# Last two groups normalised on ScalarE, tail transposes and gates in pairs, identity products in the lead, second routing weights half a visit later

**Profiler page.** How to read it: one execution, slowest core, us unless ns; L and a number is a source line. 1 busy time by engine, 2 the same in 40 slices (tenths; PEclk the granted TensorE clock), 3 DMA queues, 4 the chain that set the end, 5 groups by cost and what they waited for, 6 DMA issues and landing times.

```text
span 450.1 us, 9986 instructions
## 1 busy us (share of the span) xinstructions
PE 428.8 (95%) x3662; PEld 172.0 (38%) x3662; DVE 393.8 (88%) x516; ACT 361.5 (80%) x561; POOL 159.3 (35%) x320
## 2 busy tenths in 40 slices
PE   8797999999999999999999999999999999989996
PEld 8543222222222222222222222222254475755663
DVE  4799899999999999999999999999964589787574
ACT  1774798989989899888999989989877585777782
POOL 5872776131331221421212112122125146745420
PEclk9998899999999999999999999999998799999999
DMA  5134011202112032130212212120000043426443
GB/s 159 30 46 68 4 27 22 38 10 39 22 26 34 13 39 41 27 51 16 38 37 30 30 17 39 19 31 8 6 7 5 1 164 123 123 79 194 123 149 90
DMA packets 26314, 22.77 MB, mean 51 GB/s; under 512 B 8804, under 2 KB 21130, under 8 KB 26266
## 3 DMA queue, kind: packets, MB, share of 16 engines
q1 hardware_dynamic: 23178, 20.99, 21.6%
q0 software_dynamic: 2528, 0.43, 0.6%
q10 hardware_dynamic: 560, 0.72, 0.5%
HBM read 13.33 MB, written 1.11 MB: 32 GB/s over the span
## 4 chain that ended last, share of the span: by engine, by line
DVE 56%; PE 31%; POOL 4%; issue 4%; ACT 2%; DMA 1%; DVEq 0%; ACTq 0%; POOLq 0%
DVE tile_max L782 49%; PE ps L1111 7%; PE ps L1201 5%; PE ps L1097 4%; PE ps L1177 4%; PE ps L1187 3%; PE ps L1079 3%; DVE xn L775 1%; DVE neg_max L789 1%; DMA x_sb<-in_L_attn_qkv_dram 1%; POOL rstd L418 1%; PE ps L1025 1%; DVE stats L760 1%; DVE h2T L852 1%; ACT probs L662 1%
## 5 line engine op out<-in xcount | busy, mean ns | idle before, releaser
L782 DVE TENSOR_REDUCE tile_max<-ps 128x2 f32<-128x1024 f32 x256 | 295.7, 1216 | 7.8 <-PE ps L1079 7.7
L662 ACT ACTIVATE probs<-ps 128x1024 f32<-128x1024 f32 x341 | 265.0, 808 | 41.1 <-PE ps L1097 36.3
L1111 PE MATMUL ps<-probs,VS 128*9 128x256 f32 x2048 | 144.8, 386 | 0.0
L1097 PE MATMUL ps<-QS,KS 51*128 51x512 bf16 x512 | 137.3, 389 | 1.5 <-ACT probs L662 0.7
L1079 PE MATMUL ps<-KS,QS 48*128 48x512 bf16 x512 | 119.3, 388 | 10.3 <-DVE tile_max L782 4.9
L1111 PEld LDWEIGHTS ps<-probs,VS 128*9 128x9 f32 x2048 | 39.6, 90 | 80.3 <-issue 52.4
L447 POOL DMA_DIRECT2D QS<-max_rows x64 | 35.6, 557 | 82.5 <-ACT max_rows L639 82.5
L1097 PEld LDWEIGHTS ps<-QS,KS 51*128 51x128 bf16 x512 | 34.0, 94 | 66.5 <-issue 34.4
L1079 PEld LDWEIGHTS ps<-KS,QS 48*128 48x128 bf16 x512 | 25.6, 93 | 77.8 <-DVE tile_max L782 48.7
L437 POOL TENSOR_TENSOR max_parts<-neg_max,zeros 128x8 bf16<-128x8 f32 x32 | 6.3, 196 | 119.3 <-DVE neg_max L789 119.2
L844 DVE TENSOR_TENSOR h_parts<-h1T,h_parts 128x512 fp32r<-128x512 f32 x32 | 23.0, 723 | 17.7 <-ACT h_parts L700 17.7
(11 more groups left out here) (134 smaller groups left out, 346.6 us busy)
## 6 DMA issues: line engine op xcount, KB each, us to landing
q_parts<-cw_rows_dram SPq DMA_DIRECT2D x16, 512.0 KB, 4.1
w<-in_L_ffn_w_dram SPq DMA_DIRECT2D x32, 64.0 KB, 3.1
attnT<-o_sb SPq DMA_DIRECT2D x126, 8.0 KB
KS<-k_parts SPq DMA_DIRECT2D x30, 48.0 KB
QS<-q_parts SPq DMA_DIRECT2D x30, 48.0 KB
x_sb<-in_L_attn_qkv_dram SPq DMA_DIRECT2D x4, 256.0 KB, 5.3
QS<-max_rows POOLq DMA_DIRECT2D x64, 3.0 KB, 1.8
w3s<-in_L_ffn_w_dram SPq DMA_DIRECT2D x16, 64.0 KB, 1.9
```

The costliest lines, as they stand in the source:

```text
L662: nc.scalar.activation(probs[:, first % NH:first % NH + wide, :], ps[:, bank:bank + wide, :], ACT.Exp, scale=SCALE).then_inc(probs_rdy, wide)
L782: nc.vector.tensor_reduce(tile_max[:, (i // KT) % 4, i % KT, :], ps[:, bank:bank + 2, :], AX.X, ALU.max).then_inc(tile_done, 1)
L1097: mm(ps[:, ST0 + h % 3, :], KS[r:r + ROWS, slot, kt * P:(kt + 1) * P], QS[r:r + ROWS, slot, half * HALF:(half + 1) * HALF], start=True, st ...
L1111: ins = mm(ps[c * 32:c * 32 + D + 1, AV, 0:QW], VS[:, 2 * n + a, kt, 0:D + 1], probs[:, (2 * i + a) % NH, q * QW:(q + 1) * QW], start=(kt ...
```

**Old kernel.**

| what | before |
|---|---|
| time, median of 3 runs | 452.74 us (450.9 to 453.35) |
| the profiled execution's own time; its span | 452.0 us; 450.1 us |
| mean granted clock of TensorE | 0.981 |
| busy: TensorE, VectorE, ScalarE, GpSimd | 95%, 88%, 80%, 35% of the span |
| chain that ended last: VectorE, TensorE | 56%, 31% of the span |

**Task.**

```python
sa, ca, ga, sb, cb, gb = (mod[:, 0], mod[:, 1], mod[:, 2], mod[:, 3], mod[:, 4], mod[:, 5])
...
h = _layernorm(x, axis=-1) * (1 + ca) + sa
x = x + ga * _L0_attn_ref(h, L0_attn_w_in, L0_attn_b_in, L0_attn_w_out, L0_attn_b_out)
h = _layernorm(x, axis=-1) * (1 + cb) + sb
x = x + gb * _L0_ffn_ref(h, L0_ffn_gate_w, ...)
...
# the feed-forward part
probs = jax.nn.softmax(x @ gate_w.T + gate_b, axis=-1)
_, topi = jax.lax.top_k(probs, K)
onehot = jax.nn.one_hot(topi, E, dtype=probs.dtype)
cw = jnp.einsum('bske,bsk->bse', onehot, probs[..., :K])
for e in range(E):
    h = jax.nn.relu(x @ w1[e] + b1[e])
    h = jax.nn.relu(h @ w2[e] + b2[e])
    h = h @ w3[e] + b3[e]
    out = out + cw[..., e:e + 1] * h
```

**Modification.**

1. In the lead, three products of the identity with itself follow each of the last three score tiles (i = 15 to 17), written to bank `ST0` before it is first used, and three more follow the first key scores of the first turn. The first `attend` step moves from its former place to place 5 of the list.
2. In the tail, the four transposes and the four gate products of each of the first two groups are issued two by two, with attention work between.
3. The normalisation of the last two groups moves from VectorE (`ln_norm`) to ScalarE (`normal_rows`), and GpSimd works out the shift, minus mean times rstd, after each rstd (`shift_of`).
4. In visit 7 the transposes of the second entry's routing weights move from the first half to the second, and ScalarE's copies of them with it.

```diff
@@ -237,14 +237,14 @@
 
         def attend_places():
 
-            places, waiting, since = {}, [], 0
+            places, waiting, since = {5: [0]}, [], 0
             for place in range(7 * TURNS):
                 since += 1
                 j, slot = divmod(place, 7)
                 waiting += {0: [3 * j - LAG, 3 * j - LAG + 1], 3: [3 * j - LAG + 2]}.get(slot, [])
                 while waiting and (waiting[0] % KT or since >= REST):
                     i = waiting.pop(0)
-                    if 0 <= i < STEPS:
+                    if 0 < i < STEPS:
                         places.setdefault(place, []).append(i)
                         if i % KT == KT - 1:
                             since = 0
@@ -550,10 +550,19 @@
             for g in range(GB):
                 split_rows(g)
             last_rows()
+            def shift_of(g):
+
+                at = slice((g - GB) * GT, (g - GB + 1) * GT)
+                link(nc.gpsimd.tensor_scalar(mean_rstd[:, at], mv[:, tiles(g), 0], -1.0, None, ALU.mult))
+                pool.wait_ge(ln_rstd, G + g + 1)
+                nc.gpsimd.tensor_tensor(mean_rstd[:, at], mean_rstd[:, at], rstd[:, tiles(g)], ALU.mult).then_inc(shift_rdy, 1)
+
             split_weights(3)
             rstd_of(GB, G)
+            shift_of(GB)
             split_weights(4)
             rstd_of(GB + 1, G)
+            shift_of(GB + 1)
             for v in range(5, VISITS):
                 split_weights(v)
                 scale_last(v - 1)
@@ -612,21 +621,21 @@
                 middle_part(n // 2, n % 2)
                 if n + 2 < 2 * GB:
                     upper_part((n + 2) // 2, n % 2)
-            def normal_rows(g):
-
-                act.wait_ge(shift_rdy, 1)
-                act.wait_ge(xnT_mm, g - 1)
+            def normal_rows(g, src, done):
+
+                act.wait_ge(shift_rdy, 1 if not done else g)
+                act.wait_ge(xnT_mm, done + g - 1)
                 for t in range(GT):
                     at = g * GT + t
-                    ins = nc.scalar.activation(xn[:, g % 2, t, :], x_sb[:, at, :], ACT.Identity,
+                    ins = nc.scalar.activation(xn[:, g % 2, t, :], src[:, at, :], ACT.Identity,
                                                bias=mean_rstd[:, at - GB * GT:at - GB * GT + 1], scale=rstd[:, at:at + 1])
                 ins.then_inc(xn_rdy, 1)
 
-            normal_rows(GB)
+            normal_rows(GB, x_sb, 0)
             act.wait_ge(mod_mm, 3)
             nc.scalar.copy(g_raw[:, :, :, :], ps[:, AV, :].rearrange("p (m b e) -> p m b e", m=2, b=B)).then_inc(gates_raw, 1)
             modulate(GB, 0, GATE, 0, 1)
-            normal_rows(GB + 1)
+            normal_rows(GB + 1, x_sb, 0)
             v_by_heads(0)
             modulate(GB + 1, 0, AV, 0, 1)
             for n in range(2 * GB):
@@ -725,11 +734,13 @@
                 hidden2(s, 0)
                 if s == 5:
                     route_exponent(1)
-                if s == 7:
-                    gate_columns(1)
                 if s + 1 < VISITS:
                     hidden1(s + 1, 1)
                 hidden2(s, 1)
+                if s == 7:
+                    gate_columns(1)
+                if s in (1, 2):
+                    normal_rows(GB + s - 1, x2, G)
                 if s == 2:
                     modulate(GB, G, free_bank(GB), 3, 4)
                 if s == 3:
@@ -964,12 +975,8 @@
                     route_second(1)
                 if s + 1 < VISITS:
                     split_h1(s + 1, 1)
-                if s == 1:
-                    ln_norm(x2, GB, G)
                 if s >= 1:
                     weigh(s - 1, 1)
-                if s == 2:
-                    ln_norm(x2, GB + 1, G)
                 if s == 4:
                     route_logits(1)
                 if s == 5:
@@ -989,10 +996,10 @@
         def _(pe):
             mm, tr = nc.tensor.matmul, nc.tensor.transpose
 
-            def keep_busy(times):
+            def keep_busy(times, bank=0):
 
                 for _ in range(times):
-                    mm(ps[:, 0, 0:P], ident[:, :], ident[:, :], start=True, stop=True)
+                    mm(ps[:, bank, 0:P], ident[:, :], ident[:, :], start=True, stop=True)
 
             def modulation(parts, bank):
                 for m in parts:
@@ -1006,13 +1013,14 @@
             modulation(range(2), GATE)
             keep_busy(5)
 
-            def xn_transposes(g, done, bank):
+            def xn_transposes(g, done, bank, some=range(GT)):
                 pe.wait_ge(xn_rdy, done + g + 1)
                 if g >= 2 and done:
                     pe.wait_ge(hT_rdy, done + g - 1)
-                for t in range(GT):
+                for t in some:
                     ins = tr(ps[:, bank, t * P:(t + 1) * P], xn[:, g % 2, t, :], ident[:, :])
-                ins.then_inc(xnT_mm, 1)
+                if t == GT - 1:
+                    ins.then_inc(xnT_mm, 1)
 
             def project_qk(g, *which):
                 pe.wait_ge(hT_rdy, g + 1)
@@ -1137,6 +1145,10 @@
                     project_v(2 * i - 13)
                 if i == 13:
                     value_bias()
+                if i == 15:
+                    pe.wait_ge(q_hi, G)
+                if i >= 15:
+                    keep_busy(3, ST0)
             pe.wait_ge(v_rdy, G)
             pe.wait_ge(stacks_set, 2)
             pe.wait_ge(bvo_rdy, 1)
@@ -1158,13 +1170,14 @@
                              start=True, stop=True)
                 ins.then_inc(y_mm, 1)
 
-            def gate(g):
+            def gate(g, some=range(GT)):
                 pe.wait_ge(hT_rdy, G + g + 1)
-                for t in range(g * GT, (g + 1) * GT):
+                for t in (g * GT + n for n in some):
                     at = t % KT * NX
                     ins = mm(ps[:, GATES[g // GB], at:at + NX], hT[:, t * P:(t + 1) * P], gate_wT[:, :],
                              start=True, stop=True)
-                ins.then_inc(gate_mm, 1)
+                if t == g * GT + GT - 1:
+                    ins.then_inc(gate_mm, 1)
 
             def first_layer(v, j):
 
@@ -1225,6 +1238,8 @@
                 if 2 * j < CLUSTERS:
                     key_scores(6 * j)
                     key_scores(6 * j + 1)
+                if j == 0:
+                    keep_busy(3, AV)
                 attends(j, 0)
                 if 2 * j < CLUSTERS - 1:
                     key_scores(6 * j + 2)
@@ -1239,24 +1254,28 @@
                 if j == TAIL + 1:
                     project_out(1)
                 if j == TAIL + 2:
-                    xn_transposes(0, G, 0)
+                    xn_transposes(0, G, 0, (0, 1))
                 if j == TAIL + 3:
-                    gate(0)
+                    gate(0, (0, 1))
                 if j == TAIL + 4:
                     first_layer(0, 0)
                 attends(j, 2)
                 if 2 * j + 1 < CLUSTERS:
                     key_scores(6 * j + 3)
                     key_scores(6 * j + 4)
+                if j == TAIL + 2:
+                    xn_transposes(0, G, 0, (2, 3))
+                if j == TAIL + 3:
+                    gate(0, (2, 3))
                 attends(j, 3)
                 if AHEAD + 3 * j + 1 < STEPS:
                     row_scores(AHEAD + 3 * j + 1, 1)
                 if j == TAIL:
                     spread_sums(1)
                 if j == TAIL + 2:
-                    xn_transposes(1, G, 1)
+                    xn_transposes(1, G, 1, (0, 1))
                 if j == TAIL + 3:
-                    gate(1)
+                    gate(1, (0, 1))
                 if j == TAIL + 4:
                     first_layer(0, 1)
                 attends(j, 4)
@@ -1265,6 +1284,10 @@
                 attends(j, 5)
                 if j == TAIL:
                     project_out(0)
+                if j == TAIL + 2:
+                    xn_transposes(1, G, 1, (2, 3))
+                if j == TAIL + 3:
+                    gate(1, (2, 3))
                 if AHEAD + 3 * j + 2 < STEPS:
                     row_scores(AHEAD + 3 * j + 2, 0)
                 attends(j, 6)
@@ -1293,7 +1316,7 @@
                     if (s, j) == (4, 0):
                         gate(GB)
                         gate(GB + 1)
-                    if (s, j) == (7, 0):
+                    if (s, j) == (7, 1):
                         gate_transposes(1)
                     if (s, j) == (NX + BEHIND, 1):
                         turn_back(0)
```

**Forecast.** The prediction took VectorE to set the time in the rounds, TensorE in the attention's tail and the expert visits. It summed 452.7 - 1.5 - 1.5 - 1.3 - 0.2 to about 448.2 us, range 444.0 to 453.0 us.

**Effect.** Run time went up by 0.99%.

The changed kernel took 455.51 us (median of 6 executions, 454.65 to 458.11) and the kernel before 452.05 us beside it (6 executions, 449.17 to 457.18). The ratio is 1.0099, with an interval of 1.0054 to 1.0144: slower by about 1%, where 448.2 us had been forecast. The ratios here leave out executions that lay far above the fastest of their kernel, so a ratio need not equal that of the medians.

What follows compares the result with a forecast made beforehand.

Steps and rivals of the forecast that it cites:

- Both terms of the expert visits: Expert visits: -1.3 us from later transposes of the routing weights, -0.2 us from ScalarE normalising the last groups.
- the term of the lead: Lead: identity products mostly fill TensorE's idle time; if they hold the clock, nearly VectorE's whole 1.67 us gap goes: -1.5 us.
- the term of the tail: Tail: gates interleaved in pairs have an even chance to hold the clock or shorten its low stretch: -1.5 us on average.
- ScalarE's normalisation: Expert visits: ScalarE waits for GpSimd's shift, then normalises ahead of its next hidden layers, giving back about its gain: -0.2 us.
- the later routing weights: Visit 7: later transposes let the other half visit cover TensorE's 1.3 us wait for the routing weights: -1.3 us.
- The weights did land in time for the last layer: Visit 8: the later weights still land before its last layer needs them; no size given.
- The step that failed: Lead: with the clock held, VectorE's list sets what follows, so nearly its whole 1.67 us gap goes: -1.5 us.
- The 4 us: Tail: full clock about halves the work there, but VectorE's routing chain of about 7 us caps the gain at about 4 us.
- The way to slower that the prediction named: Lead, tail: clock still falls, later and longer; visits: ScalarE's shift wait delays them; about 455 us. Slower by over 0.5%: 0.12.

**Why the prediction was wrong.**

The forecast was 448.2 us, 4.5 us faster, from four terms: -1.5 us in the lead, -1.5 us in the tail, -1.3 us for the routing weights and -0.2 us for the normalisation. The kernel became 3.0 to 3.5 us slower by the medians (455.51 against 452.05 us, and 455.99 against 452.98 us when both were measured again). Both terms of the expert visits had the wrong sign, the term of the lead came out at about a fifth of its size, and the term of the tail cannot be told from falls of the clock that come and go without the change.

**The main cause is the expert visits.** From the first transpose of the routing weights to the end they took 91.51 to 91.55 us in five traces with the old visits and 92.5 to 93.8 us in five traces with the new ones: 1.0 to 2.3 us longer, where 1.5 us shorter had been forecast. Two parts of the change act there.

The first is ScalarE's normalisation. The prediction had it that the normalisation, moved from VectorE to ScalarE, gives back about as much as it wins: -0.2 us. ScalarE takes its list in order, and the last group's rows need the shift (minus mean times rstd) from GpSimd, which comes after that group's rstd. The timeline of ScalarE in the changed kernel:

```profile
375.94 0.69 ACT L716 ACTIVATE k_parts<-ps,b2T 128x512 f32<-128x512 f32 x1
379.35 1.65 ACT L630 ACTIVATE xn<-x_sb,mean_rstd,rstd 128x128 f32<-128x128 f32 x4 [2.72 <-POOL mean_rstd L558]
380.90 0.76 ACT L585 ACTIVATE hT<-ps,modT 128x512 f32<-128x512 f32 x1
```

It stood for 2.72 us, and the next hidden layers stood behind it. TensorE's wait for the rows rose from 0.84 to 1.26 us, and the gates of the last two groups began 25.95 instead of 25.28 us after the first routing transpose (25.95 to 25.98 us in the five traces with the new visits, 25.23 to 25.28 us in the five with the old). VectorE did gain the time, and spent it waiting, up to 5.0 us at once, for ScalarE's hidden layers. With VectorE normalising again and all else as changed, the gates began at 25.29 us and the visits took 91.97 us: so of the 1.0 us of the first trace this part is about 0.6 us.

The second is the later routing weights. The prediction had it that issuing their transposes in the other half of visit 7 would cover a wait of 1.3 us on TensorE: -1.3 us. The wait was real, but it is VectorE that was late: its routing chain, which ends with `cw`, stands ahead of the remainder (`h_parts`) that the next second layer needs, so TensorE waited 1.35 us there instead. VectorE's timeline in the changed kernel:

```profile
402.90 0.22 DVE L948 TENSOR_TENSOR cw<-r_b,pr 128x64 f32<-128x64 f32 x1
403.05 0.68 DVE L855 TENSOR_TENSOR h_parts<-h1T,h_parts 128x512 fp32r<-128x512 f32 x1
```

And the move had a cost that was not looked for. SyncE's list first stores the routing weights, then loads the rows of the next visits, then the raw weights of later experts. Its queue in the third repeated trace of the kernel before, and in the changed kernel:

```profile
400.79 0.30 SPq L377 DMA_DIRECT2D cw_rows_dram<-attnT  x1
402.56 0.33 SPq L379 DMA_DIRECT2D q_parts<-cw_rows_dram  x1
402.94 0.90 SPq L339 DMA_DIRECT2D w<-in_L_ffn_w_dram  x2
```

```profile
407.22 0.30 SPq L377 DMA_DIRECT2D cw_rows_dram<-attnT  x1
409.01 0.33 SPq L379 DMA_DIRECT2D q_parts<-cw_rows_dram  x1
409.38 0.91 SPq L339 DMA_DIRECT2D w<-in_L_ffn_w_dram  x2
```

Counted from the first routing transpose (356.99 and 360.36 us) the weights are asked for at 45.95 and 49.02 us, 3.1 us later (with VectorE normalising it is 48.25 us, so 0.8 us of the delay come with the normalisation). GpSimd then waited for them for 5.34 us instead of 2.53 us:

```profile
406.78 0.98 POOL L492 TENSOR_TENSOR w_parts<-w,zeros 128x256 fp32r<-128x256 f32 x1 [2.53 <-DMA w<-in_L_ffn_w_dram]
```

```profile
413.37 0.80 POOL L492 TENSOR_TENSOR w_parts<-w,zeros 128x256 fp32r<-128x256 f32 x1 [5.34 <-DMA w<-in_L_ffn_w_dram]
```

TensorE's weight load then waited 0.7 us for GpSimd's split. With VectorE normalising, the later routing weights are the only part of the change left in the visits, and these took 0.45 us longer than before (91.97 against 91.52 us). In the repeated trace of the changed kernel TensorE waited 1.11 us for that split, and the visits took 93.77 us. The part was not undone by itself; its share rests on that difference and on these rows. The weights did land in time for the last layer, as the prediction had it: no engine waits for their rows in the changed kernel's waits from 355 us on.

**The lead** was forecast at -1.5 us: identity products fill TensorE's idle time, hold the clock, and VectorE's gap of 1.67 us goes. They did hold it: in all five traces with them the clock was at 1.00 when they began and stayed there to the end of the lead, and in all six without them it fell between 37 and 47 us. The step that failed is that this frees VectorE. The three products put in at each of four places take 0.94 us by the timeline and do not all fall into idle time: TensorE's transpose of the second maxima came 3.2 us after their join instead of 1.9 us (45.28 to 48.51 us, before 40.98 to 42.88 us), GpSimd's list stood behind it, and VectorE waited 0.90 and 0.54 us, nearly the whole of the gap again. The join and the transpose on the timelines of the kernel before and of the changed kernel:

```profile
40.98 0.17 DVE L789 TENSOR_REDUCE neg_max<-tile_max 128x8 f32<-128x16 f32 x1
...
42.88 0.28 PE L1085 MATMUL ps<-ident_bf,max_parts 128*24 128x128 bf16 x1
```

```profile
45.28 0.17 DVE L800 TENSOR_REDUCE neg_max<-tile_max 128x8 f32<-128x16 f32 x1
...
48.51 0.23 PE L1093 MATMUL ps<-ident_bf,max_parts 128*24 128x128 bf16 x1
```

From the first score tile to the join of the 32nd tile's maxima the changed kernel took 40.4 us where 18 instead of 7 identity products ahead of the first score tile kept the clock at 1.00 throughout. Without the later products, and with the clock at 0.50 for about 7 us, the kernel before took 40.6 us, and 41.1 us with the same 18 products. With an early fall it was 44.1 to 44.4 us with the later products against 42.8 to 44.8 us in the kernel before, but that stretch holds falls that come ahead of the products. Counted from the join of the 16th tile's maxima, whose score tiles all stand ahead of the products, to that of the 32nd, it is 20.2 to 20.6 us in the five traces with the products and 20.1 to 20.9 us in the six without: on average 0.3 us shorter, where 1.5 us had been forecast.

**The tail** was forecast at -1.5 us, from an even chance that transposes and gates issued in pairs hold the clock or shorten its low stretch, and a gain of up to about 4 us if they do. From the last join of maxima to the first transpose of the routing weights the first trace of the changed kernel took 27.2 us at full clock, against 30.8 us before, which looks like a success of the pairs. That is not shown: with the transposes and gates back at four by four (and 18 identity products ahead of the first score tile) that stretch also ran at full clock, in 26.8 us, and so it did in one repeated trace of the kernel before; with the pairs, the clock fell there in another trace. In all it fell in one of five traces with the pairs and in three of six without. The 4 us were right for the one low stretch of 10 us, but the other three were of 3.4 us and cost 1.2 to 1.3 us. At full clock the pairs cost 0.4 us.

**What the two first traces suggest, and what is not so.** Their difference, 2.8 us, splits into +4.1 us up to the 32nd tile's join, +1.3 us from there to the last join, -3.6 us in the tail and +1.0 us in the visits. The first and the third belong to single executions: the kernel before, traced three more times, had the same early fall each time, and a low stretch in the tail twice, of 4 us instead of 10. TensorE's lists in both kernels are equal up to 43 us. Bridging TensorE's wait for the first keys with identity products removed the early fall in all three kernels in which it was done, and brought the changed kernel to 451.7 us beside 455.17 us for the kernel before, so the early fall is not the change's. In the kernel before, the same longer row of identity products took the early fall away too, but left the time where it was (452.35 us beside 452.98 us, a ratio of 1.0004).

The Trainium skill, "TensorE: Matmul & The Clock Gate", Part 1, says that the point at which the clock changes differs from run to run of the same kernel, since it depends on where the chip's own watch stands when the work begins. This case agrees: the opening identity products, 40 entries in the records and the same in all kernels, took 6.55 to 7.61 us in the eleven traces.

**The way to slower that the prediction named** was about 455 us, if the clock falls again in both places, a little later and for longer, and ScalarE's wait for the shift holds up the visits. The second condition came, at 2.72 us of waiting and about 0.6 us of the visits. The first did not: the clock of the changed kernel did not fall in the tail in either of its two traces, and its falls in the lead came ahead of the identity products. That the time was near 455 us is in that part luck.

**What stays open.** The change's own terms, about -0.3 us in the lead, +0.4 us in the tail at full clock and +1.0 to +2.3 us in the visits, make +1.1 to +2.4 us, and 3.0 to 3.5 us were measured between medians of executions that each spread over 3.5 to 9.3 us. The stretch from the 32nd tile's join to the last one may hold the rest: 267.4 and 267.6 us in both traces of the unmodified changed kernel, against 266.2 to 266.4 us in the four of the unmodified kernel before. There GpSimd waited 7.2 us instead of 6.0 us for a load of last-layer weights ahead of the split of the maxima. That wait is not bound to the change: the kernel before with 18 identity products ahead of the first score tile waited 7.5 us, and changed kernels whose trace has no early fall waited 6.1 to 6.2 us and took 266.5 us there. Why the load lands later was not tried.

The slowdown itself was measured twice, beside a kernel before at 452.05 and at 452.98 us. In the session in which the kernel before took 455.17 us (25 executions) the changed kernel was timed only with a part undone or with the longer row of identity products; with VectorE normalising it took 454.99 us there. Whether the change costs as much where the kernel before is as slow as that is not shown.

**What to carry to other kernels.**

Before work is moved to an engine that looks idle, look at what it will wait for in the middle of its ordered list, and what stands behind it: 1.65 us of work, moved to ScalarE, came with 2.7 us of standing. A wait that is moved off one instruction surfaces at the next that the same late engine feeds, and whatever stands behind it in a DMA queue moves as well. A single trace before and after can show a clock fall that belongs to the execution; trace the same kernel again, and compare stage by stage, before a stretch of low clock is put down to the change.

**What was not expected of the hardware.**

The same program, the kernel before, traced four times, had its first stretch of low clock in different places: 41 to 49 us once, and within 22 to 34 us three times, each of these after TensorE had waited 2.64 to 2.92 us for the first keys. When that wait was filled with identity products (0 to 0.34 us left) the fall was gone in three traces out of three.

In the first microseconds the views print a clock of 1.00 although TensorE does half the products per microsecond that it does later. The trace holds no clock record there: the first one begins at 5.38 us in the changed kernel and at 7.40 us in the first trace of the kernel before, which is where the products double their rate, and the views print 1.00 where there is no record. The stretches of 1 us of the changed kernel:

```profile
3.00:4.00 1.00, 1.00 (x6) 1.00 (x6) 0.00 (x0) 0.07 (x1) 1.00 (x1) 1.00 0.96 345
...
7.00:8.00 1.00, 1.00 (x12) 1.00 (x11) 0.97 (x6) 0.00 (x0) 1.00 (x1) 1.00 1.09 245
```

VectorE's normalisation of the last group took 2.80 us for four tiles in the kernel before, while GpSimd split expert weights in operations of 128x256 elements, and 1.09 us in the tail of the attention, where GpSimd's operations beside it were of 128x4 elements. The Trainium skill, "GPSIMD Engine Reference", section 1, Specifications, says that GpSimd shares its interfaces to SBUF with VectorE, and that some VectorE instructions contend there. The two durations agree with that, though no run here varies GpSimd's work alone. ScalarE took 1.65 us for the same four tiles.
